# Causal attention scores in half units over four row groups, with a reordered correlation and gate tail

**Profiler page.** The page is one execution under the profiler, slowest core; times in us unless marked ns, Lnnn a source line. Parts: engine busy times, 40 slices in busy tenths (PEclk is TensorE's granted clock), DMA queues, the critical chain, the costliest instruction groups (busy, mean ns, idle before and its releaser), DMA issues.

```text
span 516.1 us, 7421 instructions
## 1 busy us (share of the span) xinstructions
PE 420.5 (81%) x2834; PEld 250.5 (49%) x2834; DVE 263.3 (51%) x675; ACT 213.0 (41%) x405; POOL 96.8 (19%) x152
## 2 busy tenths in 40 slices
PE   0898684878895986789777699999999966795996
PEld 0546443554462554466574344354534553444636
DVE  3789968343635346125333586335423375763261
ACT  1695333456663654456233240334433523331120
POOL 3200537261361224001011360000000020010000
PEclk9999978989997999799989796579756997988899
DMA  8100000030000000000030000000000000000000
GB/s 311 42 0 1 2 0 1 1 122 1 1 1 0 2 1 2 0 3 1 1 138 0 1 1 1 0 1 1 1 0 1 2 1 1 0 1 11 10 0 22
DMA packets 4786, 8.90 MB, mean 17 GB/s; under 512 B 400, under 2 KB 3600, under 8 KB 4368
## 3 DMA queue, kind: packets, MB, share of 16 engines
q1 hardware_dynamic: 4752, 8.43, 4.8%
HBM read 7.90 MB, written 0.52 MB: 16 GB/s over the span
## 4 chain that ended last, share of the span: by engine, by line
PE 44%; DVE 8%; ACT 3%; issue 2%; POOL 1%; DVEq 0%; ACTq 0%
PE ps L850 4%; PE ps L829 3%; PE ps L710 3%; PE ps L831 2%; PE ps L735 2%; PE ps L752 2%; PE ps L670 2%; PE ps L708 2%; PE ps L584 2%; PE ps L733 1%; PE ps L687 1%; PE ps L703 1%; PE ps L759 1%; ACT regB L980 1%; PE ps L741 1%
## 5 line engine op out<-in xcount | busy, mean ns | idle before, releaser
L980 ACT ACTIVATE regA<-ps,shift,rnk 128x256 f32<-128x256 f32 x80 | 37.8, 572 | 27.6 <-PE ps L584 20.9
L1033 ACT ACTIVATE regA<-ps 128x512 f32<-128x512 f32 x48 | 27.8, 597 | 37.2 <-PE ps L735 34.2
L1488 POOL TENSOR_TENSOR rnk<-ssq,half 128x8 f32<-128x8 f32 x24 | 40.3, 1679 | 2.0
L1350 DVE TENSOR_REDUCE regA<-ps 128x2 f32<-128x512 f32 (+1 forms) x48 | 31.2, 687 | 17.0 <-PE ps L703 15.0
L1473 POOL TENSOR_SCALAR rtmp<-mv 128x2 f32<-128x2 f32 x24 | 5.5, 228 | 178.6 <-DVE mv L1101 178.1
L881 ACT ACTIVATE regA<-ps 128x256 f32<-128x256 f32 (+2 forms) x44 | 20.9, 502 | 31.3 <-PE ps L723 17.2
L457 PE MATMUL ps<-w_k,regB 128*128 128x128 f32 x96 | 17.2, 323 | 18.1 <-DVE regB L1170 17.4
L1069 ACT ACTIVATE regA<-ps 128x512 f32<-128x512 f32 x18 | 10.8, 597 | 48.8 <-PE ps L829 48.8
L584 PE MATMUL ps<-regA,regB 64*128 64x256 f32 x128 | 18.8, 411 | 14.2 <-ACT regA L881 3.4
L1163 DVE TENSOR_TENSOR regA<-ps,regA 128x256 f32<-128x256 f32 x16 | 6.8, 425 | 38.4 <-PE ps L467 38.1
L980 ACT ACTIVATE regB<-ps,shift,rnk 128x256 f32<-128x256 f32 x48 | 22.8, 578 | 8.7 <-PE ps L584 8.7
(11 more groups left out here) (289 smaller groups left out, 989.9 us busy)
## 6 DMA issues: line engine op xcount, KB each, us to landing
regB<-in_e SPq DMA_DIRECT2D x1, 1736.0 KB, 6.8
w_x<-in_xw SPq DMA_DIRECT2D x1, 1219.0 KB, 11.0
w_k<-in_k SPq DMA_DIRECT2D x1, 1157.0 KB, 6.5
regA<-in_h SPq DMA_DIRECT2D x1, 544.0 KB, 6.3
w_m<-in_m SPq DMA_DIRECT2D x1, 530.0 KB, 7.3
w_f<-in_f SPq DMA_DIRECT2D x1, 514.5 KB, 9.1
x<-in_x SPq DMA_DIRECT2D x1, 512.0 KB, 4.2
cx<-in_ctx SPq DMA_DIRECT2D x1, 512.0 KB, 8.5
```

Of the source, the lines that this page charges most:

```text
L980: last = act.activation(pT[n % XH][:, kt, :], scores[:, kt, :], ACT.Exp, bias=shift[:, 1:2], scale=rnk[:, kt // 2, 2 * b + kt % 2, n % XH: ...
L1033: act.activation(pT1[:, n % 3, part * 512:(part + 1) * 512], pbank(for_act, key), ACT.Exp, scale=1.0 / 11.3125)\
L1350: vec.tensor_reduce(dst, pbank(for_vec, key).rearrange("p (j k) -> p j k", j=heads), AX.X, ALU.max).then_inc(vec_free, 1)
L1488: pool.tensor_tensor(rnk[:, s, tile, :], ssq[:, s, tile, :], half[:, 0:XH], ALU.pow).then_inc(rnk_ready, 1)
```

**Old kernel.**

| what | value |
|---|---|
| median of 3 | 521.52 us |
| profiled execution: time, span | 517.89 us, 516.1 us |
| busy PE, DVE, ACT, POOL | 81%, 51%, 41%, 19% |
| `row` scores of batch 0 alone (start of L701 to start of the first `stack`) | 306.9 to 317.1 us |
| iterations n = 0 to 11, with the stacks of batches 1 to 3 | 319.9 to 396.5 us |
| iterations n = 12 to 19, to the last attention residual | 396.5 to 432.4 us |
| the rest | 432.4 to 516.1 us |
| granted clock in 320:330, 330:340, 340:350, 350:360, 360:370, 370:380, 380:390, 390:400 | 0.67, 0.59, 0.83, 1.00, 0.94, 0.50, 0.50, 0.69 |
| PE busy of 10 us in 350:360, 370:380, 410:420, 420:430 | 10.00, 10.00, 8.16, 4.00 |
| DVE maximum over a 512-column bank (L1350) | 687 ns, 48 of them |
| ACT exponential of a 512-column bank (L1033), copy of 256 columns (L881) | 597 ns, 387 ns |
| weight load of 128x128 bf16 (L708) | 100 ns |
| fp32 matmul of 512 columns over 128 rows (L831) at full clock | 0.86 us in two records |

**Task.**

```python
# causal attention: 16 heads of 8 dims, rotary Q and K, fp16 scores
score = Q @ swapaxes(K, -1, -2) / sqrt(float16(dim))
score = score - 1e10 * (1 - tril)
attn = softmax(score) @ V
x = x + merge(attn) @ ow
# correlation: irfft(rfft(Q) * conj(rfft(K))) over time, top 5 delays per channel,
# softmax of them as weights, V rolled by each delay (mod 8), summed, @ wo
x = x + corr(layernorm(x), ctx)
# experts: sigmoid gate, top 4 of 16, renormalised; 16 gated units of 64 and a shared one of 128
g = sigmoid(xf @ gate_w.T); topv, topi = top_k(g, 4)
x = x + routed(layernorm(x)) + shared
```

**Change tried.**

`row` and `col` of a unit become one step `scores`, in two halves of two heads. A half holds the row scores of unit n (two banks) and the column scores of the unit four places back (two banks), 384 columns used of each. Its four mask matmuls come first, then eight 32-row matmuls which take the four row groups in turn. Heads are numbered so that the four heads of a unit lie in the four row groups. VectorE and ScalarE read two banks in one instruction, if they are neighbours in the ring. `pv` and `back` come one iteration later. The correlation of p = 0 is threaded in one link per half unit; `turn` and `out` of the last batch come ahead of the gate's choice, which is split: `choose` (VectorE arithmetic) and `choice` (transposes and their copy).

```diff
+        def two_banks(uses, first, second):
+            assert uses.number[second] == uses.number[first] + 1
+            b = uses.first + uses.number[first] % 4
+            if uses.number[first] % 4 < 3:
+                return [(ps[:, b * 512:(b + 2) * 512].rearrange("p (g n) -> p g n", g=2), slice(0, 2))]
+            return [(pbank(uses, key).unsqueeze(1), slice(k, k + 1)) for k, key in enumerate((first, second))]
...
-        AORDER = [("row", 0, i) for i in range(4)] + [("stack", 0, 0)]
-        for n in range(4 * B + 4):
+        AORDER = [("scores", n, gp) for n in range(4) for gp in range(2)]
+        for n in range(4 * B + 5):
             b, i = n // 4, n % 4
+            if 0 <= n - 2 < 4 * B:
+                AORDER.append(("pv", (n - 2) // 4, (n - 2) % 4))
+            if 0 <= n - 3 < 4 * B:
+                AORDER.append(("back", (n - 3) // 4, (n - 3) % 4))
+            if n >= 8 and i == 0:
+                AORDER.append(("out", b - 2, 0))
+            if b < B and i == 0:
+                AORDER.append(("stack", b, 0))
+            if b < B:
+                AORDER.append(("scores", n + 4, 0))
+            if 12 <= n < 16:
+                AORDER.append((("rows5", "queries", "delays", "mix")[n - 12], 0, 0))
+            if b < B:
+                AORDER.append(("scores", n + 4, 1))
+            if n >= 4 and i == 3:
+                AORDER.append(("turn", b - 1, 0))
+            if 12 <= n < 19:
+                AORDER.append((("turn5", "spectra", "weights", "out5", "rows6", "turn6", "logits")[n - 12], 0, 0))
+        EORDER = [("rows5", 1, 0), ("up", 0, 8), ("turn5", 1, 0), ("choose", 0, 0), ("queries", 1, 0), ("choice", 0, 0), ("spectra", 1, 0), ("up", 0, 0)]
...
+        EORDER += [("rows6", 1, 0), ("up", 0, 5), ("turn6", 1, 0), ("up", 0, 6), ("logits", 1, 0), ("up", 0, 7), ("choose", 1, 0)]
+        EORDER += [("down", 0, 0), ("down", 0, 1), ("up", 1, 8), ("choice", 1, 0)] + [("up", 1, c) for c in range(8)] + [("down", 1, 2), ("down", 1, 3)]
+        def rows_of(n, gp):
+            return [(n // 4, n % 4, g) for g in (2 * gp, 2 * gp + 1)] if n < 4 * B else []
+        def columns_of(n, gp):
+            return [(n // 4 - 1, n % 4, g) for g in (2 - 2 * gp, 3 - 2 * gp)] if n >= 4 else []
...
+                if kind == "scores":
+                    rows = [vec_bank(("row", *key)) for key in first]
+                    cols = [act_bank(("col", *key)) for key in second]
+                    for banks, at, name in ((rows, P, "mask_row"), (cols, 0, "mask_col")):
+                        for t in banks:
+                            pe.matmul(t[:, at:at + 2 * P]..., KB["ident"], KB[name]..., start=True, stop=False)
+                    for t, (bb, j, g) in zip(rows, first):
+                        r, at = slice(32 * g, 32 * g + 32), bb * S
+                        pe.matmul(t[:, 0:S], qst[r, 0, j, at + P:at + S], kst[r, j, at:at + S], start=False, stop=True)
+                    for t, (bb, j, g) in zip(cols, second):
+                        pe.matmul(t[:, P:3 * P], kst[r, j, at:at + P], qst[r, 1, j, at:at + S], start=False, stop=True)
+                    (then the 128-column matmuls of rows and of cols in the same way)
...
+                    for scores, of in two_banks(for_act, first, second):
+                        act.activation(pT1[:, (b - 4) % 3, g:g + of.stop - of.start, :], scores[:, :, 0:3 * P], ACT.Exp, scale=1.0 / 11.3125)
...
+                    for scores, of in two_banks(for_vec, first, second):
+                        vec.tensor_reduce(mx[:, b, 1, i, heads], scores[:, :, 0:S], AX.X, ALU.max)
+                        vec.tensor_reduce(mx[:, b, 0, i, heads], scores[:, :, S:S + P], AX.X, ALU.max).then_inc(vec_free, of.stop - of.start)
```

More of the change, by code:

```diff
@@ L226, in decoder @@
         sixteen = a.f32(1)
-        mx = a.f32(B * 2 * 16).rearrange("p (b q i j) -> p b q i j", b=B, q=2, i=4)
+        mx = a.f32(B * 2 * 16).rearrange("p (b q j g) -> p b q j g", b=B, q=2, j=4)
         mneg = a.f16(2 * 2 * 4 * 128).rearrange("p (v q j c) -> p v q j c", v=2, q=2, j=4)
@@ L233, in decoder @@
         oT1 = a.f32(2 * 256).rearrange("p (v n) -> p v n", v=2)
-        pT1 = a.f32(3 * 1536).rearrange("p (v n) -> p v n", v=3)
+        pT1 = a.f32(3 * 1536).rearrange("p (v g n) -> p v g n", v=3, g=4)
         prod = w_m[:, 0:1024].rearrange("p (f n) -> p f n", f=2)
@@ L350, in decoder @@
                 UNIT[s, tile] = len(UNIT)
-        AORDER = [("row", 0, i) for i in range(4)] + [("stack", 0, 0)]
-        for n in range(4 * B + 4):
+        AORDER = [("scores", n, gp) for n in range(4) for gp in range(2)]
+        for n in range(4 * B + 5):
             b, i = n // 4, n % 4
-            if b + 1 < B:
-                AORDER.append(("row", b + 1, i))
-            if b < B:
[L358 to L365, removed]
-                AORDER.append(("turn", b - 1, 0))
[L367 to L377, removed]
+            if 0 <= n - 2 < 4 * B:
+                AORDER.append(("pv", (n - 2) // 4, (n - 2) % 4))
@@ new lines, in decoder @@
+            if n >= 4 and i == 3:
+                AORDER.append(("turn", b - 1, 0))
+            if 12 <= n < 19:
+                AORDER.append((("turn5", "spectra", "weights", "out5", "rows6", "turn6", "logits")[n - 12], 0, 0))
+        EORDER = [("rows5", 1, 0), ("up", 0, 8), ("turn5", 1, 0), ("choose", 0, 0), ("queries", 1, 0), ("choice", 0, 0), ("spectra", 1, 0), ("up", 0, 0)]
+        EORDER += [("delays", 1, 0), ("up", 0, 1), ("weights", 1, 0), ("up", 0, 2), ("mix", 1, 0), ("up", 0, 3), ("out5", 1, 0), ("up", 0, 4)]
@@ L691, in _ @@
                 p, c, pair = b, i, (2 * b, 2 * b + 1)
[L692 to L712, removed]
@@ new lines, in _ @@
+                n, at = 4 * b + i, b * S
+                if kind == "scores":
+                    first, second = rows_of(b, i), columns_of(b, i)
+                    if first and b % 8 == 0 and i == 0:
+                        act_has(("st", b // 8, 0, 3))
+                        vec_has(("st", b // 8, 1, 3))
+                    if second and b % 4 == 0 and i == 0:
+                        act_has(("st2", second[0][0], 1))
+                    rows = [vec_bank(("row", *key)) for key in first]
+                    cols = [act_bank(("col", *key)) for key in second]
+                    for banks, at, name in ((rows, P, "mask_row"), (cols, 0, "mask_col")):
+                        for t in banks:
+                            pe.matmul(t[:, at:at + 2 * P].rearrange("p (m k) -> p m k", m=2), KB["ident"],
+                                      KB[name].unsqueeze(1).broadcast_to([P, 2, P]), start=True, stop=False, skip_group_check=True)
+                    for t, (bb, j, g) in zip(rows, first):
+                        r, at = slice(32 * g, 32 * g + 32), bb * S
+                        pe.matmul(t[:, 0:S], qst[r, 0, j, at + P:at + S], kst[r, j, at:at + S], start=False, stop=True, skip_group_check=True)
+                    for t, (bb, j, g) in zip(cols, second):
+                        r, at = slice(32 * g, 32 * g + 32), bb * S
+                        pe.matmul(t[:, P:3 * P], kst[r, j, at:at + P], qst[r, 1, j, at:at + S], start=False, stop=True, skip_group_check=True)
+                    for t, (bb, j, g) in zip(rows, first):
+                        r, at = slice(32 * g, 32 * g + 32), bb * S
+                        pe.matmul(t[:, S:S + P], qst[r, 0, j, at:at + P], kst[r, j, at:at + P], start=False, stop=True,
+                                  skip_group_check=True).then_inc(vec_full, 1)
+                    for t, (bb, j, g) in zip(cols, second):
+                        r, at = slice(32 * g, 32 * g + 32), bb * S
+                        pe.matmul(t[:, 0:P], kst[r, j, at + P:at + S], qst[r, 1, j, at + P:at + S], start=False, stop=True,
+                                  skip_group_check=True).then_inc(act_full, 1)
@@ L725, in _ @@
                         last.then_inc(act_full, 1)
[L726 to L743, removed]
                 elif kind == "pv":
-                    act_has(("col", b, i, 2))
+                    act_has(("col", b, i, 1))
                     if n == 0:
@@ L749, in _ @@
                     t = act_bank(("apv", b, i))
[L750 to L753, removed]
+                    for g in range(4):
+                        o, h, prob = t[32 * g:32 * g + 32, 0:S], 4 * i + g, pT1[:, n % 3, g, :]
+                        pe.matmul(o, va1[:, 2 * b, h, :], prob[:, P:3 * P], start=True, stop=False)
+                        last = pe.matmul(o[:, P:S], va1[:, 2 * b + 1, h, :], prob[:, 0:P], start=False, stop=True)
                     last.then_inc(act_full, 1)
@@ L1028, in _ @@
                                  pbank(for_act, ("st2", b, jj)).rearrange("p (j q) -> p j q", j=2))
[L1029 to L1034, removed]
+                elif kind == "scores" and columns_of(b, i):
+                    first, second = [("col", *key) for key in columns_of(b, i)]
+                    full(second)
```

(22 more changed lines are left out.)

**Predicted.** Attention was taken to be bound by TensorE, with VectorE binding at full clock after the change. Savings of 24 us less 3 in the units, net 6 and 4 behind them, together 31 us, made 490 us, range 477 to 505.

**Effect.** The edit saved 7.9% of the run time.

The changed kernel takes 480.06 us (477.51 to 483.51, four runs) beside 521.33 us (519.96 to 523.24, four runs) for the kernel before: a ratio of 0.921 with a 95% interval of 0.9144 to 0.9276. Where the runs of one kernel lie more than 1.5% apart, a ratio takes the quicker ones alone. The profiled span is 478.9 us, against 516.1.

A forecast was written before the change was run, and what follows sets the result against it.

The forecast's parts named there:

- TensorE bounds the units, and 32-row groups overlap: Attention, TensorE-bound: row groups overlap, switches fall from twelve to four; a unit needs TensorE about 2.9 us, 4.9 at half clock.
- VectorE binds a unit at 3.3 us at full clock: Attention units after the change: two reductions a half about 2.2 us, with normalising and latencies 3.3 us, bind instead of TensorE.
- Seven of twelve units stay at half clock, 24 us less 3: Attention: 2.6 us off slow units, 1.2 off fast; about seven slow of twelve give 24 us, less 3 for stalls.
- The tail: 6 us up to the last `out`, 4 us for the second choice: After the units: correlation links hide under short halves, net 6 us; second choice goes under the down matmuls, 4 us.
- The way to the other side: Attention: row groups do not overlap, joint waits cost more than switches save; about 527 us, chance 0.02 slower by over 1%.

**Why the forecast was right, and where it was too small.**

The kernel was forecast at 490 us (477 to 505) and took 480.06 us. The direction and the kind of gain were right; the gain was 41 us, not 31, and one term was mis-sized. Of the 31 us, 21 were forecast for the attention units and 10 for what comes behind them; the profiled executions show 32.1 and 8.8 us, less 3.7 us by which the part ahead of them ended later.

**The main cause** is that the attention scores take TensorE far less time, and that they then run at full clock. The twelve units with row and column scores went from 78.68 to 46.59 us. Two parts make this up:

- The clock, some 20 us. The kernel before was granted 0.70 in this stretch, the changed one 0.96. With each mask matmul of the kernel before issued twice, the stretch ran at full clock and took 68.99 us; taking the 0.87 us that the second masks add to each of twelve units off again puts the kernel before at an estimated 58.6 us at full clock.
- Less work, the other 12 us (58.6 to 46.59 us, by the same estimate). Measured with each mask matmul issued twice, where all three kernels so measured hold the full clock in the units, it is 16.4 us: 68.99 us in the kernel before, 63.14 us with masks gathered but all heads of a unit on one row group, 52.57 us with four row groups. So the overlap of the 32-row matmuls gives 10.6 us and all else 5.9 us. It is less without the doubled masks because their second half cost the changed kernel only 6.0 us, part of it in time in which TensorE had waited.

A switch between mask and small matmuls costs 0.109 us (twelve more of them made a unit at half clock 7.99 us instead of 6.68), 0.107 us at full clock, and the change took eight of twelve out of a unit. The clock of a stretch comes from one profiled execution each, but the mean over the whole kernel says the same in all runs: 0.876 to 0.912 in 20 runs of the kernel before, 0.915 to 0.932 in four of the changed one, 0.930 to 0.952 in the 18 runs with doubled masks.

**TensorE bounds the units, and 32-row groups overlap.** Right. TensorE was busy all 78.68 us before. After, four matmuls on four row groups start within 0.01 us, and the eight of a half take 0.27 us up to the next mask, where they take 0.76 us with the heads of a unit on one row group. The Trainium skill, page "TensorE: Matmul & The Clock Gate", section "Part 3: Packing small matmuls — row/col tiling", says that small matmuls on different row groups run concurrently; by that rule, the trace agrees.

**VectorE binds a unit at 3.3 us at full clock.** The size was near, 2.7 to 3.2 us in units without a `stack` or a `turn`, and the reason wrong. The chain goes from the matmuls of a half to ScalarE's exponential (0.82 us for two banks) and back to `pv`, which waits up to 0.33 us for the PSUM bank freed by it. It is a round trip through a ring of four banks, with no engine busy all the time: VectorE is busy 30.84 of 46.59 us, TensorE 40.64.

**Seven of twelve units stay at half clock, 24 us less 3.** This is the step that failed. It carried the clock of the kernel before over to the new code. The half clock ended with the first `stack`, all later units were at 1.00, and the stretch gave 32.1 us instead of 21. Seven units at the 4.9 us that was forecast for half clock, instead of the 3.11 us that one took, are 12.5 us, about the size of the miss.

How full TensorE's time is does not tell its clock here: at 95% busy with doubled masks the changed kernel held 1.00, at 97% busy with one row group and single masks it was granted 0.77, and the kernel before, without any gap, 0.70 with single and 1.00 with doubled masks. In the kernel before the clock fell while TensorE was busy without a break (stretch, length, busy PE; the clock is the third number from the end):

```profile
360.00:370.00 10.00, 10.00 (x93) 5.48 (x92) 5.37 (x15) 5.04 (x9) 0.94 (x2) 0.94 0.01 2
370.00:380.00 10.00, 10.00 (x58) 3.76 (x50) 3.41 (x8) 2.56 (x5) 0.00 (x0) 0.50 0.00 0
```

The Trainium skill, page "TensorE: Matmul & The Clock Gate", section "HAM oscillation — how this bites in real kernels", lays a falling clock to idle gaps of TensorE. In these runs it fell where the profile shows none, and the measurement decides. The profile counts the exposed weight loads of 0.11 us as busy, so a part played by pauses as short as these is not ruled out.

**The tail: 6 us up to the last `out`, 4 us for the second choice.** Right within what can be told. The traces before and after show 4.5 and 4.3 us. With the old order put back behind the new scores the kernel took 492.0 us, so the order is worth 12 us in the new kernel: 9.1 us up to the last `out`, of which 3.9 us are TensorE's busy time at a lower clock, and 3.7 us behind it. The last `out` came at 397.77 us instead of 430.79, ahead of the first choice; that choice came back on the chain behind it (403.26 to 407.13 us), as forecast. The second one runs under the `down` matmuls.

**The way to the other side**, row groups that do not overlap and about 527 us, did not come. Its price was too high as well: with all heads of a unit on one row group, and so without overlap, the kernel took 505.02 us, and its units 65.32 us against 78.68 us before. Only with the masks apart as well was the kernel slower than before, at 536.07 us.

**What to carry to other kernels.**

Put matmuls of few rows that follow one another on different row groups (here each also wrote a PSUM bank of its own; no run put two in one bank), and gather the full-height ones ahead of them: each switch in between cost about 0.11 us here. Before pricing a change of TensorE work, read the granted clock of the stretch, and give the forecast a branch in which the clock changes with the code; a run with some 128-row matmuls doubled showed cheaply here what the clock held back. An engine busy for 100% of a stretch may be running at half its rate: TensorE was busy all 10 us from 370 to 380 us in the kernel before, at a clock of 0.50.

**What the runs showed of the hardware.**

Added work can cost nothing, and a stretch can even get shorter by it. The kernel before, with 0.87 us more of TensorE in each unit, ran the twelve units in 68.99 us instead of 78.68 us, at a granted clock of 1.00 instead of 0.70. The changed kernel on one row group did the same, 63.14 us with doubled masks against 65.32 us with single ones, 1.00 against 0.77. As whole kernels neither can be told from the quickest runs without the added work: 507.57 us beside 507.07 to 512.71 us, and 499.12 us beside 497.09 and 498.15 us. In all these cases TensorE was busy 95% of the stretch or more. What the clock goes by is not settled: with one row group and single masks it was 0.50 from 330 to 340 us and 1.00 from 350 to 400 us, for units of the same instructions, and no run added 32-row matmuls in place of the 128-row masks. The kernel before spread over 18 us on one chip (507.07 to 525.38 us) with its mean clock, while its variant with doubled masks stayed within 0.4 us in seven of ten runs.
